# Loading four pieces of W_k and W_v through ScalarE's DMA queue in an 8-core attention and adjacency kernel

**Trace summary.** How to read it: one execution, slowest core, us unless ns; L and a number is a source line. 1 busy time by engine, 2 the same in 40 slices (tenths; PEclk the granted TensorE clock), 3 DMA queues, 4 the chain that set the end, 5 groups by cost and what they waited for, 6 DMA issues and landing times.

```text
span 360.3 us, 11007 instructions; the slowest of 8 cores (352.5 to 360.3 us)
## 1 busy us (share of the span) xinstructions
PE 341.8 (95%) x4567; PEld 317.2 (88%) x4567; DVE 243.4 (68%) x693; ACT 219.2 (61%) x582; POOL 182.2 (51%) x214
## 2 busy tenths in 40 slices
PE   7987899999989999999999999999999999997996
PEld 6987799899779999999899999999999988976775
DVE  3594866698579767686558767686557766576462
ACT  3664667576956675575666675575666675663240
POOL 2262475646576733564553733564554633757050
PEclk9899699999999999999999999999999999998999
DMA  7919320000001021000300021000100010000013
GB/s 187 285 31 265 113 60 2 2 2 4 3 2 31 2 77 44 2 5 0 118 2 3 2 67 54 2 4 2 60 2 4 2 59 2 3 2 2 11 49 116
DMA packets 10953, 15.12 MB, mean 42 GB/s; under 512 B 652, under 2 KB 5272, under 8 KB 10904
## 3 DMA queue, kind: packets, MB, share of 16 engines
q1 hardware_dynamic: 10744, 13.90, 12.3%
q0 software_dynamic: 160, 0.52, 0.7%
HBM read 10.23 MB, written 4.19 MB: 40 GB/s over the span
## 4 chain that ended last, share of the span: by engine, by line
PE 80%; DVE 9%; ACT 5%; DMA 3%; issue 2%; POOL 1%; SPq 0%; POOLq 0%
PE dense L836 33%; PE dense L780 22%; PE probT L959 8%; PE score L940 7%; PE probT L918 4%; DMA stage<-L_gnn_Wk 2%; DMA stage<-L_gnn_Wo 2%; PE score L1082 1%; DVE omain L626 1%; DVE h_lo L539 1%; DVE hT_lo L539 1%; DVE pT_lo L539 1%; PE score L896 1%; PE dense L975 1%; DVE logit L660 1%
## 5 line engine op out<-in xcount | busy, mean ns | idle before, releaser
L363 POOL TENSOR_TENSOR prob<-prob,rtotal 128x512 f32<-128x512 f32 x64 | 65.8, 1040 | 93.1 <-DVE rtotal L608 93.1
L501 ACT ACTIVATE prob<-logit,low 128x256 f32<-128x256 f32 x128 | 64.1, 504 | 14.2 <-DVE low L660 14.2
L626 DVE SCALAR_TENSOR_TENSOR omain<-probT,bias_cols,orest 64x256 f32<-64x256 f32 x64 | 30.6, 478 | 54.0 <-ACT orest L448 53.0
L780 PE MATMUL dense<-hT_hi,wq_hi 64*128 64x256 f32 x208 | 59.9, 288 | 1.3 <-DVE wq_lo L546 1.3
L780 PE MATMUL dense<-hT_hi,wk_hi 64*128 64x256 f32 x208 | 59.8, 288 | 0.0
L780 PE MATMUL dense<-hT_hi,wk_lo 64*128 64x256 f32 x208 | 57.8, 278 | 0.0
L780 PE MATMUL dense<-hT_hi,wq_lo 64*128 64x256 f32 x208 | 57.8, 278 | 0.0
L780 PE MATMUL dense<-hT_lo,wk_hi 64*128 64x256 f32 x208 | 57.5, 277 | 0.0
L780 PE MATMUL dense<-hT_lo,wq_hi 64*128 64x256 f32 x208 | 57.5, 276 | 0.0
L660 DVE CUSTOM_DVE_ANT_0 logit<-score,mask 128x256 f32<-128x256 f32 x128 | 48.5, 417 | 4.5 <-PE score L940 4.5
L332 POOL TENSOR_TENSOR oT_lo<-omain,oT_hi 128x256 fp32r<-128x256 f32 x32 | 24.1, 752 | 53.5 <-ACT oT_hi L452 53.4
(11 more groups left out here) (193 smaller groups left out, 1132.9 us busy)
## 6 DMA issues: line engine op xcount, KB each, us to landing
xr<-x SPq DMA_DIRECT2D x7, 512.0 KB, 3.8
out<-xr SPq DMA_DIRECT2D x7, 512.0 KB, 2.9
stage<-L_gnn_Wq SPq DMA_DIRECT2D x4, 256.0 KB, 5.8
stage<-L_gnn_Wk SPq DMA_DIRECT2D x4, 256.0 KB, 6.3
xr<-L_gnn_Wv SPq DMA_DIRECT2D x2, 512.0 KB, 7.6
stage<-L_gnn_Wo SPq DMA_DIRECT2D x4, 256.0 KB, 6.6
stage<-L_gnn_weight SPq DMA_DIRECT2D x4, 256.0 KB, 6.3
xr<-x SPq DMA_DIRECT2D x2, 256.0 KB, 3.1
```

The lines of the kernel that those rows point to most:

```text
L363: pool.tensor_tensor(prob[:, e, :, :], prob[:, e, :, :], rtotal[:, e * NT:(e + 1) * NT].unsqueeze(2).to_broadcast((P, NT, N)), ALU.mult).t ...
L501: act.activation(prob[:, e, t, :], logit[:, e, t, :], ACT.Exp, bias=low[:, k:k + 1], scale=-1.0, accum_out=total[:, k:k + 1]).then_inc(exp ...
L626: dve.scalar_tensor_tensor(out=omain[own, :], in0=probT[e][0:HD, 0:N], scalar=bias_cols[own, 2 * DC + c:2 * DC + c + 1], in1=orest[own, :] ...
L780: mm = pe.matmul(accs[part][:, 0:N], (wq, wk)[part][s][own, k, cols(c)], hT_of(n // PAIRS)[m][own, k, :], start=(phase == 0 and k == 0 and ...
```

**Timings so far.**

| | before |
|---|---|
| time, median of 3 runs | 363.89 us (363.26 to 364.17) |
| the profiled execution's own time | 362.07 us |
| its span, slowest core (core 1) | 360.3 us (cores: 352.5 to 360.3) |
| TensorE busy (matmul) | 341.8 us, 95% |
| VectorE, ScalarE, GpSimd busy | 68%, 61%, 51% |
| mean granted TensorE clock, cores 0 to 7 | 0.986, 0.981, 0.99, 0.99, 0.995, 0.99, 1.0, 0.995 |
| SP's hardware queue | 13.90 MB of 15.12 MB |

**Reference program.**

```python
# x: (64, 256, 512) f32, adj: (256, 256) f32; Wq, Wk, Wv, Wo, weight: (512, 512) f32; H = 8, HD = 64
h = relu(layernorm(x))
q, k, v = (h @ W + b for W, b in ((Wq, bq), (Wk, bk), (Wv, bv)))      # heads of 64
scores = q @ k.T / sqrt(64) + (1 - adj) * -1e9
x = x + (softmax(scores) @ v) @ Wo + bo
h = relu(layernorm(x))
x = x + (adj @ h) @ weight + bias
```

**Patch.** The function that issues a load of a weight is moved out of SP's block and takes the queue as an argument. Pieces 0, 1 and 2 of W_k and half 0 of W_v are issued by ScalarE, ahead of its first wait; SP's block loses these four lines and keeps the order of the others.

```diff
+        def load_w(queue, name, k):
+            _, source, _, staged, pieces = WEIGHTS[name]
+            rows, cols = pieces[k]
+            queue.dma_start(staged[:, rows, cols], source.rearrange("(c p) n -> p c n", p=P)[:, rows, cols]).then_inc(w_loaded[name][k], 16)
+
         @block.sync
         def _(sp):
...
             sp.dma_start(xr[:, 0, 0, :], x[0, 0:P, :]).then_inc(x0_first_loaded, 16)
             sp.dma_start(xr[:, 0, 1, :], x[0, P:N, :]).then_inc(x_loaded[0], 16)
-            load_w("wq", 0)
-            load_w("wk", 0)
+            load_w(sp, "wq", 0)
             for n, b in enumerate((bq, bk, bv)):
                 sp.dma_start(bias_rows[n * DC:(n + 1) * DC, :], b.rearrange("(c p) -> c p", p=P)).then_inc(bias_loaded, 16)
-            load_w("wq", 1)
-            load_w("wk", 1)
+            load_w(sp, "wq", 1)
             sp.dma_start(adjn[:, :, :], adj.rearrange("(t p) m -> p t m", p=P)).then_inc(adj_loaded, 16)
-            load_w("wq", 2)
-            load_w("wk", 2)
-            load_w("wv", 0)
-            load_w("wv", 1)
+            load_w(sp, "wq", 2)
+            load_w(sp, "wv", 1)
             load_x(1)
-            load_w("wq", 3)
-            load_w("wk", 3)
+            load_w(sp, "wq", 3)
+            load_w(sp, "wk", 3)
...
+            for k in range(PAIRS - 1):
+                load_w(act, "wk", k)
+            load_w(act, "wv", 0)
             act.wait_ge(nm1_ready, 1)
```

More of the change, by code:

```diff
@@ L264, in load_w_after @@
                 for k in range(DC):
-                    load_w(name, k)
+                    load_w(sp, name, k)
             def store_out(b):
```

**Outcome.** Run time went up by 0.78%.

The changed kernel took 367.0 us against 363.86 us for the kernel before (medians of four executions each): a ratio of 1.0078, 95% interval 1.004 to 1.0116. It is slower by about 2.8 us. In the profiled executions the slowest core went from 360.3 us (core 1) to 366.0 us (core 7), and the mean of the eight cores from 356.6 to 361.4 us. The ratio leaves out one disturbed execution of 381.55 us that the median still counts, so it is the ratio that gives the 2.8 us.

The account below looks back on a forecast made before the run. The prediction took the load of W_k's first piece to hold up the slowest core's start. Its sum was 363.9 - 0.7 + 0.3 - 0.6 = 362.9 us, 8 times in 10 between 358.8 and 366.3.

Parts of the forecast that it names:

- That W_k's piece held up the start, and that moving it takes the wait away: Start of the slowest core: ScalarE waited 1.00 us for W_k's first piece; moved, hT's eviction starts near 8.0, not 8.74.
- The 0.7 us counted for it: Start: gain from hT's first eviction starting as the transposes end, if W_k's first piece lands by 7.2 us.
- 0.3 us for x or W_q landing later: Start: charge of 0.3 us because 1 MB of moved loads shares the DMA engines with x and W_q.
- the moved megabyte that nobody needed yet: Start: W_k's next two pieces and half of W_v, 1 MB formerly behind more urgent loads, now beside x and W_q.
- The clock, 0.6 us counted as won: First 24 wide matmuls: 1.78 us go to half clock; a shorter gap ahead may keep the clock, a third counted.
- That the start passes through to the end by way of W_o's load: After the start: W_o's load at 26.06 follows the same chain, so an earlier start passes through it.
- The strongest way to slower: Start: W_q's first piece lands near 8 us, eviction past 9.2, wider clock gap, about 365.5 us; any slowdown over 0.3%: 0.29.

**Why the prediction was wrong.**

The change moved the first three pieces of W_k and half of W_v to ScalarE's DMA queue. The prediction was 362.9 us, faster by 0.3%; measured were 367.0 us against 363.86, ratio 1.0078 (1.004 to 1.0116).

**The main cause.** At the start the DMA engines moved no more bytes than before, but about half of them now went through ScalarE's queue, to loads that the start needs after x and W_q or not at all, so x and W_q's first piece landed late and TensorE's first products began 1.85 us later. The start needs both halves of x and the first piece of W_q before anything else. In the first 9 us the DMA engines of a core moved 1.68 MB before and 1.64 MB after; of the latter, 0.84 MB were ScalarE's queue, so SP's queue, which holds x and W_q, moved 0.80 MB instead of 1.68 (over all eight cores 0.77 to 0.80 instead of 1.60 to 1.74). On the slowest core of each W_q's first piece landed 8.0 us after its issue instead of 4.7, and the statistics of x's second half began at 7.20 instead of 4.64 us. Over the eight cores the first eviction of the transposed h (hT), for which TensorE's projections wait, started 1.85 us later in the median (10.55 against 8.70 us), and so did the first projections (11.27 against 9.42). In the kernel before, with nothing moved but ScalarE held up by four extra activations, an eviction 2.5 us later made the time 0.94% longer (0.61 to 1.26%), about 3.4 us. At that rate 1.85 us cost 2.5 us (an estimate), and the change lost 2.8.

**That W_k's piece held up the start, and that moving it takes the wait away: right.** ScalarE's 1.00 us of waiting for it is gone. The 0.7 us counted for it needed x and W_q to stay in time, and came to nothing.

**The step that failed: 0.3 us for x or W_q landing later.** Together with the 0.7 us won the sum for the eviction was 0.4 us earlier; measured was 1.85 us later, so the term stood for about 2.25 us more than it was given, 2.55 instead of 0.3 us. It was argued from a DMA busy share of 0.63 between 4 and 6 us on one core, read as room for more. That was the lowest of the eight cores, whose median was 0.82, and there was little room: with two queues the median share was 0.90 and the median rate rose from 162 to 192 GB/s, about 60 KB in 2 us, against 1 MB moved. The Trainium skill, "DMA: Bandwidth & Descriptors", section "Issuing engines are not separate DMA queues", says that transfers started by different engines run on the same 16 DMA engines and interleave, and that issuing from several saves only the time of issuing. By that rule no bytes are won and each queue gets a part, and the 1.68 and 1.64 MB, of which SP's queue had 0.80, agree.

**Which bytes do it.** The prediction put the danger in the moved megabyte that nobody needed yet. With W_k's first piece alone on ScalarE's queue, 256 KB, the ratio was 1.0071 (1.0036 to 1.0106), like the whole change: W_q came earlier (its split at 8.3 us in the median instead of 9.5), but the statistics of x's second half began at 7.5 us. With the other three pieces alone it was 1.014 (1.0103 to 1.0178). So each part is harmful, and the parts don't add up: the later of the paths, x's second half and the first pieces of W_q and W_k, sets the eviction.

**Order or the second queue.** With all loads in one queue, but in the order in which the two had been issued, the statistics of x's second half began at 7.3 us, W_q's split at 9.3 us and the eviction at 10.6 us, as in the change, and the ratio was 1.012 (1.0082 to 1.0159). So what is served ahead of x and W_q is enough to make the late eviction. That this kernel lost more fits a further wait: on all eight cores TensorE's projections also waited for the biases, whose load had fallen behind the moved ones, and started at 12.7 us in the median against 11.3. Whether a second queue costs something besides stays open: with x's second half and W_k's first piece on ScalarE's queue, all of it needed by the start, no core waited for W_q, but five of eight evictions were still late and the ratio was 1.0042 (1.0013 to 1.007).

**The clock, 0.6 us counted as won: wrong in sign.** The prediction hoped for a higher TensorE clock at the first projections. The gain was tied to a shorter gap ahead of the projections, and the gap grew. The mean granted clock from 9 to 16 us was 0.76 on three cores and 1.00 on five before; after, it was 0.51 to 0.76 on all eight. It was also low on all eight with ScalarE held up and no load moved, so a late start is enough to lower it. It does not follow the start alone: with eight more warm-up matmuls in the change three cores with evictions at 9.43 to 9.75 us kept a clock of 1.00, where three cores of the change at 9.28 to 9.78 us had 0.52 to 0.76. The ratio was 1.0091 (1.0057 to 1.0125) even so. The first 24 wide matmuls took 5.46 us instead of 4.62 on the slowest core.

**That the start passes through to the end by way of W_o's load: right, but the delay grew there.** On the slowest core of each that load left at 29.12 instead of 26.06 us, the split that waits for it began at 36.28 instead of 32.10, and the hole in TensorE's work behind it moved from 34 to 38 us to 38 to 42 us.

**What the prediction did not look at: GpSimd's load of b_o beside W_o's.** ScalarE's split of W_o waits for the load of its first piece, and GpSimd issues the load of b_o at about the same time. Where W_o was issued first, by 1.0 us, the split began 2.5 to 3.6 us after W_o's issue, and the core's span was 352.5 to 356.0 us; where b_o was issued first, by 0.7 us, it was 5.4 to 8.8 us, and the span 357.0 to 366.2 us. That holds for all 64 cores of the eight kernels profiled, eight with W_o first and 56 with b_o first. Before, five of eight cores had W_o first; in the changed kernel none had. In the kernel before, its three cores with b_o first were also the three with the low clock, but with eight more warm-ups the three cores at full clock had b_o first, and their spans were 357.5 to 361.3 us. This is read from the traces; no run moved b_o's load, so what it costs by itself is open.

**The strongest way to slower** named the late W_q, an eviction past 9.2 us and 365.5 us. This is what happened, with x's second half beside it, which the prediction knew only as a part of the 0.3 us. The mean span of the cores rose by 4.7 us, more than the time: the slowest cores of before already had the low clock and b_o's load first, which the others now got. Core 7 of the profiled execution has in addition a clock of 0.94 from 300 us on, where the others have 0.99 to 1.00. Why that core alone fell there was not found; in the executions at 365.85 and 366.25 us no core was above 364.5 us.

**What to carry to other kernels.**

Here a second issuing queue was a change of priority, not more bandwidth: before moving a load, list what the first instruction on the critical path waits for, and keep every other byte behind it. Add up the bytes moved until that moment, for each queue; if the total does not grow, whatever the new queue gains the old one loses. A share of busy DMA engines below 1 was not free room here; read it on all cores, not on one.

Where a start has several loads that end close together, taking away the last one gains only down to the next, and delaying any of them costs at once. A delay at the start can cost more than itself at the end: here 2.5 us of held-up ScalarE made 3.4 us. Look then for two loads on different queues that are issued within a microsecond of each other, for a delay can make them change places.

**What the runs showed of the hardware that was not expected.**

Two halves of x at the heads of two queues, 256 KB each and with a piece of a weight behind each, landed between 3.4 and 6.2 us after their issue over the eight cores, where the first half at the head of the only queue took 2.6 to 3.3 us (eight cores of the kernel before). Being first in its queue does not make a load first.

Which of two loads on different queues was issued first, by 0.7 or 1.0 us, went with a large difference: W_o's first piece, 256 KB, was split 5.4 to 8.8 us after its issue on the 56 cores where GpSimd's broadcast load of 256 KB had been issued first, and 2.5 to 3.6 us after it on the eight where that load came second. On one core of the kernel before, GpSimd's queue moved 0.14 MB from 27 to 28 us, and SP's nothing, with W_o issued at 26.06.

The granted clock read 1.00 from 0 to 4 us on every core of all eight kernels profiled, but the warm-up matmuls of 256 columns did not run at the pace of later ones. In the kernel before 24 of them took 4.42 us on core 3 and 5.49 us on core 0, 0.18 to 0.23 us each, where 24 later matmuls of that width took 2.84 us, 0.12 us each. With 32 warm-ups the time was 5.36 to 6.82 us over the eight cores (median 5.92), where 24 in the same kernel had taken 4.45 to 5.49 us (median 4.96): eight more cost 0.96 us between the medians, 0.12 us each, the later pace. So in the first microseconds the granted clock does not tell how fast TensorE works, and a count of warm-up matmuls is no measure of time.
